# The inverse root of a layer norm as one power operation on GpSimd, and the fp16 high half of the rotated keys copied by ScalarE

**Profiler page.** One profiled execution on the slowest core, in us unless ns is written; L12 is line 12 of the kernel. 1 busy time (PEld: TensorE's weight loads), 2 busy tenths in 40 slices (PEclk: granted clock), 3 DMA queues, 4 the chain that ended last, 5 costly groups with the idle time before them and its releaser, 6 DMA issues.

```text
span 1126.2 us, 35038 instructions
## 1 busy us (share of the span) xinstructions
PE 1056.6 (94%) x14652; PEld 703.9 (63%) x14652; DVE 886.1 (79%) x1573; ACT 657.6 (58%) x1181; POOL 890.3 (79%) x956
## 2 busy tenths in 40 slices
PE   5799999999999999999999999999999999999461
PEld 3456666666676666666666666666666667667240
DVE  6688888778868788778878887888878787888548
ACT  3466666566656666566646665565656665667323
POOL 0389978898879988798879888897889886878623
PEclk9999999999999999999999999999999999999655
DMA  9300000000100010000100010000100020000002
GB/s 345 127 18 17 24 30 17 9 22 19 31 11 18 19 30 17 15 17 17 31 16 21 13 30 16 16 23 15 29 11 21 20 91 9 16 16 3 1 2 75
DMA packets 42556, 35.93 MB, mean 32 GB/s; under 512 B 7895, under 2 KB 39446, under 8 KB 41950
## 3 DMA queue, kind: packets, MB, share of 16 engines
q1 hardware_dynamic: 31710, 27.13, 7.8%
q10 hardware_dynamic: 10688, 6.56, 2.1%
HBM read 17.27 MB, written 2.10 MB: 17 GB/s over the span
## 4 chain that ended last, share of the span: by engine, by line
PE 85%; DVE 10%; issue 2%; DMA 1%; ACT 1%; POOL 1%; ACTq 0%; DVEq 0%
PE ps_s L788 15%; PE ps_s L787 15%; PE ps_m L658 13%; PE ps_o L705 9%; PE ps_o L708 8%; PE ps_o L715 8%; PE ps_x L731 3%; PE ps_x L646 3%; DVE mx L982 3%; PE ps_x L669 2%; PE ps_x L723 1%; PE ps_x L758 1%; DMA plo_all<-wqr_dram 1%; DVE plo_all L212 1%; PE ps_m L661 1%
## 5 line engine op out<-in xcount | busy, mean ns | idle before, releaser
L212 POOL TENSOR_TENSOR plo_all<-big 128x512 f16<-128x512 f32 x640 | 689.5, 1097 | 155.9 <-ACT big L495 154.5
L982 DVE TENSOR_REDUCE mx<-ps_m 128x1 f32<-128x512 f32 (+1 forms) x832 | 543.9, 666 | 176.6 <-PE ps_m L658 145.6
L495 ACT ACTIVATE big<-ps_s 128x512 f32<-128x512 f32 x768 | 457.3, 597 | 335.1 <-PE ps_s L788 328.7
L788 PE MATMUL ps_s<-qq,k_hx 96*128 96x512 f16 (+1 forms) x832 | 317.5, 382 | 0.0
L787 PE MATMUL ps_s<-qq,k_hl 128*128 128x512 f16 (+1 forms) x832 | 315.7, 379 | 0.4 <-ACT big L495 0.4
L658 PE MATMUL ps_m<-k_hl,qq 128*128 128x512 f16 x768 | 291.7, 381 | 3.2 <-DVE mx L982 3.0
L705 PEld LDWEIGHTS ps_o<-k,big 128*128 128x128 bf16 x3072 | 185.6, 97 | 122.5
L708 PE MATMUL ps_o<-k,big 128*128 128x64 f16 x3072 | 219.5, 193 | 0.0
L715 PE MATMUL ps_o<-k,plo_all 128*128 128x65 f16 x3072 | 218.3, 193 | 0.0
L705 PE MATMUL ps_o<-k,big 128*128 128x65 f16 x3072 | 217.5, 193 | 0.0
L212 DVE TENSOR_TENSOR plo_all<-big 128x512 f16<-128x512 f32 x128 | 172.9, 1350 | 0.0
(11 more groups left out here) (188 smaller groups left out, 894.8 us busy)
## 6 DMA issues: line engine op xcount, KB each, us to landing
qq<-q_hi SPq DMA_DIRECT2D x128, 32.0 KB, 1.9
qq<-q_hi ACTq DMA_DIRECT2D x128, 32.0 KB, 1.9
qq<-q_lo SPq DMA_DIRECT2D x128, 32.0 KB, 1.9
tables<-kv_dram SPq DMA_DIRECT2D x8, 384.0 KB
xs<-x_dram SPq DMA_DIRECT2D x4, 512.0 KB, 12.7
big<-wq_dram SPq DMA_DIRECT2D x1, 2048.0 KB, 14.4
big<-wo_t_dram SPq DMA_DIRECT2D x1, 2048.0 KB, 18.3
tables<-d_w_dram SPq DMA_DIRECT2D x2, 1024.0 KB, 6.3
```

The costliest lines, as they stand in the source:

```text
L212: eng.tensor_tensor(probs_lo(t)[0:r, :], probs(t)[0:r, :], probs_hi(t)[0:r, :], ALU.subtract).then_inc(done, 1)
L495: act.activation(probs(t)[0:r, :], ps_s[0:r, (p * KT + t) % 2, :], ACT.Exp, scale=1.0 / SC).then_inc(p_done, 1)
L788: pe.matmul(ps_s[0:r, j % 2, :], k_hx[par][:, c], qq[p % 4][0:96, 1, :], start=False, stop=True).then_inc(st_done, 1)
L982: dve.tensor_reduce(o, i, AX.X, ALU.max).then_inc(mx_read, 1)
```

**Old kernel.**

| what | value |
| --- | --- |
| time, median of 3 runs (1128.57 to 1138.16) | 1128.7 us |
| profiled execution's span | 1126.2 us |
| PE busy | 1056.6 us (94%) |
| POOL busy | 890.3 us (79%) |
| DVE busy | 886.1 us (79%) |
| ACT busy | 657.6 us (58%) |
| chain that ended last, by engine | PE 85%, DVE 10%, issue 2%, DMA 1%, ACT 1%, POOL 1% |

**Reference program.**

```python
x = x + xattn(layernorm(x), ctx_512, ...)      # x [8, 256, 256], ctx_512 [8, 1601, 64], 16 heads
x = x + ffn(layernorm(x), ...)

# xattn
kv_rope = kv_c * cos + rotate_half(kv_c) * sin
q_r = einsum("bshq,hqr->bhsr", q_big, W_qr)
k_r = einsum("bld,hdr->bhlr", kv_rope, W_kr)
attn = softmax(einsum("bhsr,bhlr->bhsl", q_r, k_r))
ctx_c = einsum("bhsl,bld->bhsd", attn, kv_rope)
out = einsum("bhsd,hkd->bshk", ctx_c, w_kc_kv) @ Wo.T

# layernorm
(x - mean(x)) / sqrt(var(x) + 1e-5)
```

**Modification.** The rotated key's high half is no longer a second addition into fp16. GpSimd makes the fp32 sum in place, and a copy of it into fp16 is the high half: by ScalarE between its exponentials (pair 2, tile 2 and pair 4, tile 8) for the keys of batches 1 to 7, by GpSimd itself for those of batch 0. The subtraction for the low half waits for that copy. A batch of keys has 10 GpSimd operations in place of 12, and their slots move. The inverse root is one power operation on GpSimd, (var + eps) to the power -0.5, in the slot of the first Newton step, with the two products for the negative mean behind it; VectorE's bit operations and the other steps go.

```diff
@@ -42,14 +42,15 @@
 ONE, HIGH, LOW = 0, 1, DC + 1
 OW = DC + 1
 HALVES = (slice(0, 8), slice(8, KT))
-PREP_OPS = 12
-KEY_SLOTS = {(0, 8): 0, (0, 12): 1, (1, 6): 2, (1, 12): 3, (2, 6): 4, (2, 12): 5,
-             (3, 4): 6, (3, 12): 7, (4, 3): 8, (4, 5): 9, (4, 8): 10, (4, 12): 11}
-ROOT_SLOTS = {(3, 1): 0, (3, 6): 1, (3, 10): 2}
+PREP_OPS = 10
+KEY_SLOTS = {(0, 8): 0, (0, 12): 1, (1, 6): 2, (1, 12): 3, (2, 8): 4,
+             (2, 12): 5, (3, 4): 6, (3, 12): 7, (4, 4): 8, (4, 12): 9}
+HIGH_SLOTS = {(2, 2): 0, (4, 8): 1}
+ROOT_SLOT = (3, 1)
 RAW_DMAS = 2
 QQ_DMAS = 16 * 6
 POST_OPS = 9
-ROOT_OPS = 17
+ROOT_OPS = 3
 FFN_DMAS = 13
 
 
@@ -312,33 +313,35 @@
                         pool.wait_ge(pads, 15)
                 else:
                     pool.wait_ge(prep, n * PREP_OPS + k)
-                c = HALVES[k // 6]
+                c = HALVES[k // 5]
+                if k % 5 == 4:
+                    pool.wait_ge(prep_high, n * 2 + k // 5 + 1)
                 ops = (
                     (rot[:, c, 0:32], raw[:, c, 32:64], sinn[:, c, 0:32], ALU.mult),
                     (rot[:, c, 32:64], raw[:, c, 0:32], sinn[:, c, 32:64], ALU.mult),
                     (raw[:, c, :], raw[:, c, :], cosn[:, c, :], ALU.mult),
-                    (k3[par][:, c, HIGH:HIGH + DC], raw[:, c, :], rot[:, c, :], ALU.add),
                     (raw[:, c, :], raw[:, c, :], rot[:, c, :], ALU.add),
                     (k3[par][:, c, LOW:LOW + DC], raw[:, c, :], k3[par][:, c, HIGH:HIGH + DC], ALU.subtract),
                 )
-                pool.tensor_tensor(*ops[k % 6]).then_inc(prep, 1)
-
-            def newton(m, i):
-
-                o = m * ROOT_OPS + 3 + 4 * i
-                ops = (
-                    (sq[:, :], rs[:, :], rs[:, :], ALU.mult),
-                    (sq[:, :], sq[:, :], hv[:, :], ALU.mult),
-                    (sq[:, :], sq[:, :], consts[:, 0, :], ALU.add),
-                    (rs[:, :], rs[:, :], sq[:, :], ALU.mult),
-                    (nmu[:, :], mv[:, :, 0], consts[:, 1, :], ALU.mult),
-                    (nmu[:, :], nmu[:, :], rs[:, :], ALU.mult),
-                )
-                for k in range(6 if i == 2 else 4):
-                    pool.wait_ge(root, o + k)
-                    pool.tensor_tensor(*ops[k]).then_inc(root, 1)
+                pool.tensor_tensor(*ops[k % 5]).then_inc(prep, 1)
+
+            def first_high(i):
+
+                pool.wait_ge(prep, 5 * i + 4)
+                c = HALVES[i]
+                pool.tensor_copy(k3[0][:, c, HIGH:HIGH + DC], raw[:, c, :]).then_inc(prep_high, 1)
+
+            def inverse_root(m):
+
+                pool.wait_ge(post, m * POST_OPS + 6)
+                pool.tensor_tensor(rs[:, :], ve[:, :], consts[:, 0, :], ALU.pow).then_inc(root, 1)
+                pool.tensor_tensor(nmu[:, :], mv[:, :, 0], consts[:, 1, :], ALU.mult).then_inc(root, 1)
+                pool.wait_ge(root, m * ROOT_OPS + 2)
+                pool.tensor_tensor(nmu[:, :], nmu[:, :], rs[:, :], ALU.mult).then_inc(root, 1)
 
             for k in range(PREP_OPS):
+                if k % 5 == 4:
+                    first_high(k // 5)
                 keys(0, 0, k)
 
             def batch(n, par):
@@ -348,14 +351,13 @@
                         make_low(pool, t, lo_p)
                         if not last(n) and (p, t) in KEY_SLOTS:
                             keys(n + 1, 1 - par, KEY_SLOTS[p, t])
-                        if not first(n) and (p, t) in ROOT_SLOTS:
-                            newton(n - 1, ROOT_SLOTS[p, t])
+                        if not first(n) and (p, t) == ROOT_SLOT:
+                            inverse_root(n - 1)
 
             batches(batch)
 
             pool.wait_ge(pv_done, B * TB)
-            for i in range(3):
-                newton(B - 1, i)
+            inverse_root(B - 1)
             pool.wait_ge(kept, 2 * B)
             pool.wait_ge(x_saved, B)
             pool.wait_ge(post, B * POST_OPS - 1)
@@ -449,6 +451,12 @@
                 c = key_half(i)
                 copy(k_hl[par][:, c], psum[:, 0:c.stop - c.start]).then_inc(kt_copied, 1)
 
+            def high_keys(n, par, i):
+
+                act.wait_ge(prep, n * PREP_OPS + 5 * i + 4)
+                c = HALVES[i]
+                copy(k3[par][:, c, HIGH:HIGH + DC], raw[:, c, :]).then_inc(prep_high, 1)
+
             def high_part(p, g):
 
                 act.wait_ge(q_done, g + 1)
@@ -493,6 +501,8 @@
                             act.wait_ge(pv_done, G + 1 - KT)
                         r = 128 if t < KT - 1 else LAST
                         act.activation(probs(t)[0:r, :], ps_s[0:r, (p * KT + t) % 2, :], ACT.Exp, scale=1.0 / SC).then_inc(p_done, 1)
+                        if not last(n) and (p, t) in HIGH_SLOTS:
+                            high_keys(n + 1, 1 - par, HIGH_SLOTS[p, t])
                         if t == 6 and not last(n) and p == 5:
                             copy_keys(n + 1, 1 - par, 1)
                         if t == 3 and not (last(n) and p >= NP - 2):
@@ -574,7 +584,7 @@
         def _(pe):
             def keys_turned(n, par, i, psum=ps_xh):
 
-                pe.wait_ge(prep, n * PREP_OPS + 6 * (i + 1))
+                pe.wait_ge(prep, n * PREP_OPS + 5 * (i + 1))
                 for t in range(KT)[HALVES[i]]:
                     c = (t % 8) * 128
                     mm = pe.transpose(psum[:, c:c + 128], k3[par][:, t, HIGH:HIGH + 128], identh[:, :])
@@ -914,7 +924,7 @@
                 pad(k_hx[i][64:65, :], SC, 7)
             for i in range(4):
                 pad(qq[i][64:96, 1, :], 0.0)
-            pad(consts[:, 0, :], 1.5)
+            pad(consts[:, 0, :], -0.5)
             pad(consts[:, 1, :], -1.0)
             dve.wait_ge(in_small, 16)
             dve.tensor_copy(identb[:, :], ident[:, :]).then_inc(dve_const, 1)
@@ -1029,12 +1039,6 @@
                     dve.bn_aggr(mv[:, st, :], stats[:, st, :]).then_inc(post, 1)
                 dve.wait_ge(post, o + 5)
                 dve.tensor_scalar(ve[:, :], mv[:, :, 1], 1e-5, None, ALU.add).then_inc(post, 1)
-                dve.wait_ge(post, o + 6)
-                dve.tensor_scalar(rs[:, :].bitcast(I32), ve[:, :].bitcast(I32), 1, None, ALU.arith_shift_right).then_inc(root, 1)
-                dve.tensor_scalar(hv[:, :], ve[:, :], -0.5, None, ALU.mult).then_inc(root, 1)
-                dve.wait_ge(root, m * ROOT_OPS + 2)
-                dve.tensor_scalar(rs[:, :].bitcast(I32), rs[:, :].bitcast(I32), -1.0, float(0x5F3759DF), ALU.mult,
-                                  ALU.add).then_inc(root, 1)
 
             def post_c(m, psum):
 
```

More of the change, by code:

```diff
@@ L105, in build_xattn_ffn @@
         mv = sb("mv", [128, ST, 2])
-        ve, hv, sq, rs = (sb(k, [128, ST]) for k in ("ve", "hv", "sq", "rs"))
+        ve, rs = (sb(k, [128, ST]) for k in ("ve", "rs"))
         nmu = sb("nmu", [128, ST])
@@ L161, in build_xattn_ffn @@
             sem(s) for s in ("ln", "ln_dev", "xn_act", "xn_dve", "xt_done", "xt_copied", "xt_low"))
-        prep, kt_done, kt_copied, in_kx = (sem(s) for s in ("prep", "kt_done", "kt_copied", "in_kx"))
+        prep, prep_high, kt_done, kt_copied, in_kx = (sem(s) for s in ("prep", "prep_high", "kt_done", "kt_copied", "in_kx"))
         q_done, qh_done, ql_done = sem("q_done"), sem("qh_done"), sem("ql_done")
```

**Effect.** Faster: a run takes 0.6% less time than it did.

The kernel became faster by a little: 1123.97 us, the median of 11 runs (1122.06 to 1125.49), against 1130.1 us before, the median of 11. The ratio is 0.994 with a 95% interval of 0.9922 to 0.9958. The forecast of no change, with a range that began at 1125, was too high.

A forecast was written before the change was run, and what follows sets the result against it. The prediction took TensorE to set the pace in the attention, busy 121.65 of 122 us. With 0 of the GpSimd savings reaching the end and at most 1 us of shifts added, it predicted 1128.5 us, range 1125 to 1134.

The forecast's parts named there:

- GpSimd's savings: In attention, two fp16 additions and eleven small operations fewer per batch: about 2.1 + 3.0 us, less the power operation.
- the sum: Over the whole kernel, 0 of the GpSimd savings reach the end, and at most 1 us of shifts is added.
- counter-case: Power operation 4 us or more; GpSimd late before second copy, ScalarE delayed up to 2 us in seven batches: about 1142 us.
- ScalarE's copies: Two copies between ScalarE's exponentials, estimated at 0.6 and 0.4 us; the second should not wait for GpSimd's sum.
- The end: After the last exponential, the chain of waits runs over VectorE, TensorE and ScalarE and not over the root.

**Why the prediction was wrong.**

**What the kernel gained, and from what.** The change brought 6.1 us (1130.1 to 1123.97 us), and the power operation did nearly all of it: alone, with the keys left as they were, it took the kernel from 1129.33 to 1123.91 us, ratio 0.9951 (0.9939 to 0.9964). The largest part, 4.0 us, is the work of three bit operations that VectorE no longer does for the first guess of the root. They took 0.46 us of VectorE's chain (from the start of the variance's operation to the next maximum it was 0.97 us before and 0.51 us with the power operation alone), and a low part behind them now starts ahead of GpSimd's next one (0.68 us instead of 1.17). VectorE had to get through the residual's statistics and these between two maxima, and TensorE waited behind it: the scores of pair 2, tiles 8 to 10 (a batch has 8 pairs of heads, a pair 13 tiles of keys) gain 0.58 us in each of the seven batches that have a root. With the three operations put back into the new kernel, and nothing reading them, the last batch, in which ScalarE makes no copies, was at that place exactly as slow as before. Another 0.28 us per batch, 1.9 us in seven batches, came at pair 5, tile 7 from a GpSimd that is no longer behind (see GpSimd's savings); batch 2 lost 0.6 us at pair 3, and why is open.

**"Time taken from GpSimd, or from the few short operations of VectorE, can only count where TensorE now waits for them, and in the attention it hardly does."** This is the step that failed, and the sum had 0 for both. It was read from TensorE's busy time, 121.65 us of 122. That share can't show short waits: a matmul of 512 columns is drawn 0.38 us long and the next can start 0.22 us after it, so a wait of under 0.16 us vanishes altogether, and a lost 0.39 us at the transposition of ctx_m showed as 0.23 us of idle time. A batch lost about 0.86 us (0.58 + 0.28) while the stretch showed 0.35 us not busy. The page did point to it in another line: VectorE stood for 10% of the chain that ended last, and 5% after. That share tells where to look and not what can be gained: 10% is 113 us, and the change brought 6. The chain from 208.8 to 216.7 us was VectorE nearly throughout, with the three operations in it.

**GpSimd's savings.** Put at 2.1 and 3.0 us per batch less the power operation, with 0 of them reaching the end. Their size was about right: GpSimd's busy time fell by 33.8 us, 4.2 us per batch, and the power operation took 0.70 us, far from the 4 us of the strongest counter-case. The 0 was not. At pair 2 it holds: with eleven small operations back on GpSimd the 0.58 us there stayed. At pair 5 it doesn't: before, GpSimd was behind and worked without a gap, VectorE's low part of tile 2 lasted 2.15 to 2.19 us beside it in each of batches 0 to 6, and TensorE's transposition of the next batch's keys waited for the queries' low part behind it. With the whole change the low part lasts 1.44 us, and that wait is gone. VectorE's bit operations are not its cause: with them put back into the new kernel, and GpSimd as light as after, 1.8 of the 1.9 us stayed. The wait also went with the power operation alone in batches 1 to 6 (low part 1.76 us), and with the keys' part alone in batch 0, which has no root; so each half of GpSimd's saving was enough where it stood alone. What the two are worth apart is not shown.

**ScalarE's copies.** Put at 0.6 and 0.4 us without a wait: 0.64 and 0.47 us, no idle time before them. Right. But the keys' part is no gift: alone, with the old root, it made the kernel slower, 1139.55 us beside 1129.33, ratio 1.0091. The copy behind pair 2, tile 2 moves GpSimd's next low part back to where VectorE's bit operations stand; the two of them that start while GpSimd works then take 0.89 and 1.03 us instead of 0.17 (measured with the three operations back in the new kernel, 1134.66 us). At that place the keys' part alone lost 7.0 us over six batches. Another 5.3 us went at pair 5, where one low part of VectorE lasted 4.1 us beside a GpSimd without gaps. Without the old root there is neither, and the copies cost nothing: 1123.97 us with them, 1123.91 us with the power operation alone. The two halves of the change are not a sum.

**The counter-case.** It had GpSimd fall behind and ScalarE wait. A GpSimd that falls behind does cost, but through VectorE: with eleven small operations more per batch (0.2 us each) the kernel took 1157.5 us, because in five of six batches one low part of VectorE lasted 7.25 us while GpSimd worked without a gap, and TensorE idled behind it (3.85 us in batch 1) and then ran 4.8 us at a mean granted clock of 0.63 to 0.65, part of them at the lower of its two levels.

**The end.** That the root of the last batch isn't on the path was right but for half a microsecond: from GpSimd's last low part to the end it is 82.9 us before and with the keys' part alone, which keeps the Newton steps on GpSimd, and 82.4 to 82.5 us in the four kernels without them. The chain of waits doesn't run over the root there, so how the 0.5 us come about is open.

**What to carry to other kernels.**

Before a saving on a side engine is called worthless because TensorE is 99.7% busy, look at the chain that ended last for the places where a side engine holds TensorE, and compare the distance between starts of TensorE's instructions with the shortest one of the same shape: short waits hide in the drawn length of matmuls. An operation of two elements on VectorE can cost up to the rest of the GpSimd operation that it starts beside (0.89 and 1.03 us here instead of 0.17; the aggregate of the statistics did not), so tiny operations belong out of the busiest part of VectorE's order. A backlog on GpSimd is a price for VectorE too. Test the halves of a joint change apart before you add them up: here the power operation alone gave 0.5%; the keys' part alone cost 0.9%, and beside the power operation nothing.

**What the runs showed that was not expected.**

- VectorE can be passed over for several GpSimd operations in a row. With eleven small operations more on GpSimd, a low part that takes 0.68 us undisturbed lasted 7.25 us, until GpSimd had run out of work: the operation that ran when it started, and six more, went ahead. With the keys' part alone it was 4.1 us, and there VectorE's turn came while GpSimd still had work: its next operation lasted 1.22 us where 0.77 is usual. What decides how many go ahead isn't shown, and it hangs on the exact order: in batch 2 of the kernel with the eleven operations the same low part took 0.74 us and nothing was lost at that place.
- The usual price is much smaller: in the kernel before, 126 of VectorE's 128 low parts started while GpSimd worked, and their median was 1.43 us.
- A power operation on a tile of 128x2 takes GpSimd 0.70 us; of the two products of the same size one took 0.19 us and the other 0.48 us in the mean.
